# A graph network's kernel: the ranks of equal keys of the second sort, made in the neighbour-sum stage instead of the moments stage

## The chip, the cores and the metric

The kernel runs on one core of one Trainium2 chip. The metric is the time of one execution in microseconds on the device, as the median of several runs; beside it stands one execution under the hardware profiler.

## What is computed

A graph of 50000 nodes with 128 features each and 25000 edges goes through four layers, each ahead of it a layer norm with ReLU and each with a residual. What matters here is the first layer, and that the later ones take the edges in the order of their target:

```python
edge_index = jnp.stack([src, dst])
h = jnp.maximum(_layernorm(x, axis=-1), 0.0)
x = x + _L0_gnn_ref(h, ..., edge_index, batch0, 0)       # attention, segment_sum by src, batch norms, MLP
h = jnp.maximum(_layernorm(x, axis=-1), 0.0)
x = x + _L1_gnn_ref(h, edge_index, ...)                  # messages, segment_sum by dst
h = jnp.maximum(_layernorm(x, axis=-1), 0.0)
x = x + _L2_gnn_ref(h, edge_index)                       # hyperbolic messages, folded by dst
h = jnp.maximum(_layernorm(x, axis=-1), 0.0)
x = x + _L3_gnn_ref(h, edge_index, edge_weight, edge_attr_50, ...)   # filters, segment_sum by dst
```

The segment sums are made by sorting the edges by key on the chip, once by `src` and once by `dst`, so that edges of one node stand side by side.

## The kernel before, in words

The program is a row of stages. Each is a block of five instruction queues (TensorE, VectorE, ACT, GpSimd, SP for the DMAs), with semaphores between them and a barrier at its end. Nothing is scheduled by a tool: the order in each queue is written out by `each_phases`, which runs a list of (lag, function) over the chunks, in a ring of R = 4 buffers, the first and last rounds unrolled and the middle in a loop. In round c each function gets chunk c less its lag.

**The sort.** Keys are in 196 tiles of 128 edges. It is a counting sort in three steps.

- Counting (`KeyCounts`, in `first_norm` for `src` and in `sum_neighbours` for `dst`): for each tile two one-hot matrices on VectorE (lines 357, 358), multiplied on TensorE into a table of counts (line 350); at the end a scan gives the first place of each key (`dve_starts`).
- Placing (`KeyPlaces`, in its own stage `place_edges` for `src`, in `node_moments` for `dst`): in pairs of tiles, VectorE makes the one-hots again (`dve_hot`), TensorE transposes the high one (psH, line 449), ACT copies the table (line 468) and the transposed one-hot (line 470), TensorE adds the counts (line 350) and looks the tile's keys up in the table (`pe_look`, line 460), VectorE picks the base out of what was looked up (line 432). An edge's place is this base plus its **rank**: how many edges ahead of it in its tile have the same key. The rank is one VectorE instruction per tile (line 429): it compares the tile's keys, laid out along the row of each partition, with the partition's own key, and sums up under a lower triangle. `dve_place` adds the two (line 437), and GpSimd scatters the records by them (`pool_send`, line 1391).
- The row of keys comes by a DMA from SP (`sp_keys`, line 399), 256 keys to all 128 partitions, 128 KB for a pair, in a ring of four. The last, shorter pair has its own buffer (`sp_last_keys`, line 391), which GpSimd fills ahead (line 403).

**The neighbour-sum stage** (`sum_neighbours`) does three things side by side. GpSimd gathers the rows of h by the source-sorted edges, 196 gathers in 49 quads, and VectorE adds them up edge by edge (line 872), each add waiting for the one before by its semaphore. VectorE makes one-hots for the `dst` counts, four tiles ahead of each quad's adds. And all 98 chunks of h are loaded by SP (line 829), transposed (line 897) and multiplied on TensorE (lines 706, 708), copied out of PSUM by ACT (lines 843, 848) and stored as Y (line 833). TensorE's round c is count(c), turn(c - 1), product(c - 2); SP's is load(c), store(c - 4). The attend stage then follows.

**The moments stage** (`node_moments`) loads Y in 98 chunks (line 1198), turns each on TensorE in two halves (psT, line 1218), takes its statistics on VectorE (line 1245), copies it on ACT (line 1231) and stores it (line 1202). The placing of the `dst` sort lies between, one pair of tiles per chunk. TensorE's round c: update of the pair's first tile, look of the pair before's second, turn(c) first half, update of the second tile, look of the first, turn(c) second half. ACT's round: table and one-hot copies of the first tile, the copy `take` of chunk c - 2, copies of the second tile. The first half of turn(c) waits for that `take`. The orders of SP and VectorE in the moments stage, and that of VectorE in the neighbour-sum stage, are written so:

```python
                each_phases(sp, n, [(0, lambda c, u: places.sp_keys(sp, c, u)), (0, load), (4, store)], R)
...
                each_phases(dve, n, [(2, lambda c, u: places.dve_place(dve, c, u)), (0, lambda c, u: places.dve_hot(dve, c, u)),
                                     (1, measure), (1, lambda c, u: places.dve_look(dve, c, u))], R)
...
                each_pair(dve, [(0, hot, quads), (0, add, n)])
```

The whole of the functions that the change touches follows.

Of the kernel before, what the change touches and what calls it, by code (L numbers as in the profile page):

```python
# [7 lines left out]
P = 128  # L8
# [5 lines left out]
R = 4  # L14
# [5 lines left out]
LO = 196  # L20
# [183 lines left out]
class SortState:  # L204


    def __init__(self, stack, nc, s, name):
# [5 lines left out]
        self.starts = sb("starts", [P, HALVES * LO])  # L213

# [146 lines left out]
class KeyPlaces:  # L361


    def __init__(self, nc, st, k, s, hold, key, rec):
        self.nc, self.k, self.s, self.hold, self.key, self.rec = nc, k, s, hold, key, rec
        self.hot_hi, self.hot_lo = st.sb("hot_hi", [P, R, HI], BF16), st.sb("hot_lo", [P, R, LO], BF16)
        self.table, self.hotT = st.sb("table", [P, R, HALVES * LO]), st.sb("hotT", [P, R, HI])
        self.keys, self.last_keys = st.sb("keys", [P, R, 2 * P], I32), st.sb("last_keys", [P, 2 * P], I32)
        self.junk, self.junk2 = st.sb("junk", [P, 2, LO]), st.sb("junk2", [P, 2, P])
        self.rank, self.base = st.sb("rank", [P, 2, 2]), st.sb("base", [P, 2, 2])  # L370
        self.place = st.sb("place", [P, s.tiles], U32)
        self.count = st.ps("count", [P, HALVES * LO])
        self.look = [st.ps(f"look{i}", [P, LO]) for i in range(2)]
        self.psH = [st.ps(f"psH{i}", [P, HI], BF16) for i in range(2)]
        (self.blank, self.hot, self.updated, self.hotT_ps, self.copied, self.hotT_sb, self.ranked, self.looked, self.placed,
         self.sent, self.step, self.last_got) = (
            st.sem(x) for x in ("blank", "hot", "updated", "hotT_ps", "copied", "hotT_sb", "ranked", "looked", "placed",
                                "sent", "step", "last_got"))
# [23 lines left out]
    def pool_clear(self, pool):  # L402
        pool.memset(self.last_keys[:], self.s.N).then_inc(self.blank, 1)

# [15 lines left out]
    def dve_look(self, dve, c, u):  # L420
        nc = self.nc
        if isinstance(c, int) and c == self.pairs - 1:
            dve.wait_ge(self.last_got, 16)
        else:
            landed(dve, self.got, c, u)
        after(dve, self.placed, c - 1)
        for q in range(2):
            t, w = c * 2 + q, u % 2 * 2 + q
            nc.vector.scalar_tensor_tensor(self.junk2[:, q, :], self.keys_of(c, u, q), self.hold.key[:, bass.ds(t, 1)], self.k.lower[:],
                                           ALU.is_equal, ALU.mult, accum_out=self.rank[:, u % 2, q:q + 1]).then_inc(self.ranked, 1)  # L430
            dve.wait_ge(self.looked, t + 1)
            nc.vector.scalar_tensor_tensor(self.junk[:, q, :], self.look[q][:], 1.0, self.hot_lo[:, w, :],
                                           ALU.mult, ALU.mult, accum_out=self.base[:, u % 2, q:q + 1]).then_inc(self.ranked, 1)
# [21 lines left out]
    def pe_look(self, pe, c, u, q):  # L455
        t, w = c * 2 + q, u % 2 * 2 + q
        pe.wait_ge(self.hotT_sb, t + 1)
        after(pe, self.ranked, t * 2 - 2)
# [14 lines left out]
def place_edges(nc, k, s, hold, key, rec):  # L473
# [3 lines left out]
    with Stage(nc, f"place_{key.tensor.name}") as st:  # L477
        places = KeyPlaces(nc, st, k, s, hold, key, rec)
        with st.run() as block:

            @block.sync
            def _(sp):
                places.sp_last_keys(sp)
                each(sp, places.pairs, lambda c, u: places.sp_keys(sp, c, u), R)

            @block.gpsimd
            def _(pool):
                places.pool_clear(pool)
# [3 lines left out]
            def _(dve):  # L492
                each_phases(dve, places.pairs, [(2, lambda c, u: places.dve_place(dve, c, u)), (0, lambda c, u: places.dve_hot(dve, c, u)),
                                                (1, lambda c, u: places.dve_look(dve, c, u))], R)
# [307 lines left out]
def sum_neighbours(nc, k, s, plan, H, Y, mix, edges, carry, hold, key, other, weight, rec):  # L802
# [3 lines left out]
    with Stage(nc, "sum0") as st:  # L806
# [5 lines left out]
        counts = KeyCounts(nc, st, k, s, hold, key, other, weight, rec)  # L812
# [8 lines left out]
        with st.run() as block:  # L821

            @block.sync
            def _(sp):
# [9 lines left out]
                each_phases(sp, m, [load, (4, store)], R)  # L834
# [2202 lines left out]
```

## Time and profile before

| | |
|---|---|
| median of 3 runs | 5331.92 us (5328.84 to 5342.7) |
| the profiled execution | 5335.46 us |
| its span in the trace | 5333.7 us |
| TensorE matmuls busy | 3558.4 us, 67% |
| VectorE busy | 3761.2 us, 71% |
| ACT busy | 3062.3 us, 57% |
| GpSimd busy | 2893.8 us, 54% |
| DMA | 726.02 MB, mean 136 GB/s |
| a load or store of a chunk (h, Y) | 256 KB |
| a load of a pair's keys | 128 KB |

The span is the time from the first to the last instruction of the profiled execution, on one clock; every start in the rows below counts from its beginning. Shares of the whole span average over stages with different limits, so stages are read one at a time: the source sort's placing lies at about 280 to 535 us, the neighbour-sum stage at about 566 to 836 us, the moments stage at about 1632 to 1938 us. SPq is SP's queue, POOL is GpSimd, DVE is VectorE, PE is TensorE. "A <- B" behind an instruction's name is what it writes and what it reads; "[0.26 <- X]" is the time its engine sat idle before it and what ended that. VectorE's instructions overlap a little, so a cost is read from start to start.

### The profile page before, as it was taken

The page shows a single profiled execution, that of the slowest core. Times are in us where ns is not written, and L with a number is a line of the kernel's source. Part 1 is how long each engine was busy: PE and PEld are TensorE (multiplying, and loading weights), DVE is VectorE, ACT ScalarE, POOL GpSimd, SP SyncE. Part 2 cuts the span into 40 slices and gives each one's busy share as a digit, 9 for nine tenths or more (in the row PEclk, how much of TensorE's full clock was granted, in tenths as well). Part 3 has the DMA queues.
Part 4 walks back from the last instruction along what each step waited for, and adds up shares of the span by engine and source line. Part 5 has one row for each costly group of instructions (what it writes and reads, how often), then busy time and mean ns, then how long its engine had stood idle before and what let it go on. Part 6 is the DMA issues. An engine that isn't in the chain of part 4 may idle for free. (4 is left out here: it accounts for less than half of the span.)

```text
span 5333.7 us, 93546 instructions
## 1 busy us (share of the span) xinstructions
PE 3558.4 (67%) x18936; PEld 2422.2 (45%) x18936; DVE 3761.2 (71%) x15046; ACT 3062.3 (57%) x8922; POOL 2893.8 (54%) x2795
## 2 busy tenths in 40 slices
PE   3388587999998969999976777756000024447764
PEld 1166466999996744444454555533000001124432
DVE  7888557999997952222287777788488877758763
ACT  5765244555555644555497566655366655559752
POOL 0067674666665642222100777757777744477377
PEclk9999798999999989999999999988555556669987
DMA  5623582111116953333399899956222223332132
GB/s 168 212 60 49 177 250 80 32 30 31 30 30 162 219 140 90 92 91 91 101 399 359 284 311 309 314 172 181 69 74 76 76 89 121 115 95 69 39 89 66
DMA packets 525363, 726.02 MB, mean 136 GB/s; under 512 B 128660, under 2 KB 287892, under 8 KB 525176
## 3 DMA queue, kind: packets, MB, share of 16 engines
q1 hardware_dynamic: 434232, 578.41, 34.7%
q0 software_dynamic: 90944, 145.77, 10.5%
q14 instruction: 149, 1.22, 0.1%
q8 instruction: 38, 0.62, 0.1%
HBM read 411.36 MB, written 326.86 MB: 138 GB/s over the span
## 5 line engine op out<-in xcount | busy, mean ns | idle before, releaser
L1353 ACT ACTIVATE mlp_g<-mlp_psG,mlp_b 128x512 f32<-128x512 f32 x392 | 269.3, 687 | 332.1 <-PE mlp_psG L1329 331.6
L1368 DVE SCALAR_TENSOR_TENSOR mlp_u<-mlp_psU,mlp_b,mlp_t 128x512 f32<-128x512 f32 x98 | 73.6, 751 | 531.6 <-PE mlp_psU L1335 531.6
L1384 POOL DMA_INDIRECT mlp_attr_rows<-in_edge_attr,dst_edge x196 | 195.2, 996 | 457.9 <-DMA attr_sorted<-mlp_attr_rows 424.1
L1384 POOL DMA_INDIRECT edge_from_rows<-normed_stream,edge_twice x196 | 211.2, 1077 | 368.6 <-DVE edge_twice L1724 309.2
L1000 POOL DMA_INDIRECT attend_hs<-normed,attend_gidx x196 | 283.0, 1444 | 212.8 <-ACT attend_gidx L1082 178.5
L2548 PE MATMUL fold_psF<-dst_through,ones 128*128 128x1 f32 x2 | 0.6, 347 | 574.1 <-PEq L142 574.1
L1148 PE MATMUL attend_psM<-ident,attend_prod 128*128 128x128 f32 x3136 | 382.3, 275 | 0.8 <-DVE attend_prod L1070 0.8
L1148 PEld LDWEIGHTS attend_psM<-ident,attend_prod 128*128 128x128 f32 x3136 | 375.2, 192 | 3.6 <-DVE attend_prod L1070 1.4
L1329 PE MATMUL mlp_psG<-mlp_t,mlp_w 128*128 128x512 f32 x784 | 354.3, 595 | 13.1 <-ACT mlp_t L1347 13.1
L1335 PE MATMUL mlp_psU<-mlp_g,mlp_w 128*128 128x512 f32 x784 | 352.3, 592 | 0.0
L1391 POOL DMA_INDIRECT out<-fold_y,dst_last x196 | 194.2, 991 | 224.9 <-ACT fold_y L2516 172.3
L1391 POOL DMA_INDIRECT normed<-update_h,dst_last x196 | 204.8, 1045 | 114.6 <-ACT update_h L697 60.9
L2548 PEld LDWEIGHTS fold_psF<-dst_through,ones 128*128 128x128 f32 x2 | 0.5, 310 | 574.4 <-issue 574.4
L1008 POOL DMA_INDIRECT attended<-attend_y,attend_sidx x196 | 213.7, 1090 | 76.3 <-issue 57.0
L1391 POOL DMA_INDIRECT rec_dst<-dst_sort_recs,moments_place x196 | 191.3, 976 | 113.6 <-issue 73.4
L1027 DVE TENSOR_TENSOR attend_prod<-attend_qvk 128x1024 f32<-128x1024 f32 x196 | 238.5, 1217 | 11.3 <-ACT attend_qvk L1097 11.3
L1391 POOL DMA_INDIRECT out<-update_y,dst_last x196 | 198.2, 1011 | 83.5 <-issue 58.9
L1329 PEld LDWEIGHTS mlp_psG<-mlp_t,mlp_w 128*128 128x128 f32 x784 | 149.4, 191 | 201.7 <-issue 199.4
L1070 DVE TENSOR_TENSOR attend_prod<-attend_prob,attend_qvk 128x1024 f32<-128x1024 f32 x196 | 239.2, 1220 | 2.4 <-PE attend_psM L1148 2.2
L1384 POOL DMA_INDIRECT edge_rows<-normed_stream,dst_key x196 | 205.5, 1048 | 59.7 <-issue 59.7
L1032 DVE TENSOR_REDUCE attend_score<-attend_prod 128x64 f32<-128x1024 f32 x196 | 235.4, 1201 | 0.1
L2562 PE MATMUL fold_psY<-fold_xin,ident 128*128 128x512 f32 x98 | 92.9, 1047 | 213.1 <-DVE fold_res L2449 213.1
(590 smaller groups left out, 12993.0 us busy)
## 6 DMA issues: line engine op xcount, KB each, us to landing
normed_stream<-norm_xh SPq DMA_DIRECT2D x98, 512.0 KB, 4.7
edge_xh<-normed_stream SPq DMA_DIRECT2D x196, 256.0 KB, 6.0
norm_xin<-in_x SPq DMA_DIRECT2D x194, 256.0 KB
normed<-norm_h SPq DMA_DIRECT2D x98, 256.0 KB, 2.0
sum_h<-normed SPq DMA_DIRECT2D x98, 256.0 KB
attended<-sum_y SPq DMA_DIRECT2D x98, 256.0 KB
moments_y<-attended SPq DMA_DIRECT2D x98, 256.0 KB
mlp_out<-moments_turned SPq DMA_DIRECT2D x98, 256.0 KB
```

The source lines that it names most:

```text
L1000: pool.indirect_dma_start(out=hs[:, u, :], out_offset=None, in_=H, in_offset=bass.IndirectOffsetOnAxis(ap=gidx[:, u:u + 1], axis=0), bound ...
L1008: pool.indirect_dma_start(out=Y, out_offset=bass.IndirectOffsetOnAxis(ap=sidx[:, u:u + 1], axis=0), in_=y[:, u, :], in_offset=None, bounds ...
L1027: nc.vector.tensor_tensor(prod[:, u % 2].rearrange("p (h g d) -> p h g d", h=HEADS, g=HEADS), q4, k4, ALU.mult).then_inc(prod_done, 1)
L1032: nc.vector.tensor_reduce(score[:, u % (2 * G), :], prod[:, u % 2].rearrange("p (a d) -> p a d", d=DH), AX.X, ALU.add).then_inc(score_done, 1)
L1070: nc.vector.tensor_tensor(prod2[:, u % 2].rearrange("p g (h d) -> p g h d", h=HEADS), p4, v4, ALU.mult).then_inc(mix_done, 1)
L1148: last = nc.tensor.matmul(psM[v][:], prod2[:, v, g, :], k.ident[:], start=g == 0, stop=g == HEADS - 1)
L1329: nc.tensor.matmul(psG[m][:], w1[:, m * P:(m + 1) * P], t[:, u, :], start=True, stop=True).then_inc(G_ps, 1)
L1335: last = nc.tensor.matmul(psU[u % 2][:], w2[:, m, :], g[:, u % 2, m, :], start=m == 0, stop=m == M - 1)
L1353: nc.scalar.activation(g[:, u % 2, m, :], psG[m][:], ACT.Gelu, bias=b1[:, m:m + 1]).then_inc(G_sb, 1)
L1384: pool.indirect_dma_start(out=dst, out_offset=None, in_=table, in_offset=bass.IndirectOffsetOnAxis(ap=idx, axis=0), bounds_check=bound, oo ...
L1391: pool.indirect_dma_start(out=table, out_offset=bass.IndirectOffsetOnAxis(ap=idx, axis=0), in_=src, in_offset=None, bounds_check=bound, oo ...
L2562: nc.tensor.matmul(psY[i % 2][:], k.ident[:], xin[:, i % 2].rearrange("p j d -> p (j d)"), start=True, stop=False)
```

## The change

The rank becomes a class of its own, `KeyRanks`, with the key loads, the fill of the last buffer and the rank instruction. Its result is kept for all 196 tiles in a new tile `hold.rank` of the sort's state. For the source sort the class is used in the same stage as before, with both ranks of a pair now ahead of both lookups. For the `dst` sort it is used in the neighbour-sum stage: SP loads a pair's keys ahead of each load of h, GpSimd fills the last buffer ahead of the gathers, VectorE makes four ranks between the one-hots and the adds of each quad. The moments stage keeps only the placing.

```diff
 class SortState:
...
+        self.rank = sb("rank", [P, s.tiles])
...
+class KeyRanks:
...
+        self.keys, self.last_keys = st.sb("keys", [P, R, 2 * P], I32), st.sb("last_keys", [P, 2 * P], I32)
+        self.junk = st.sb("rank_junk", [P, 4, P])
...
     def sp_keys(self, sp, c, u):
         if isinstance(c, int) and c == self.pairs - 1:
             return
-        after(sp, self.ranked, 4 * (c - R + 1))
+        after(sp, self.ranked, 2 * (c - R + 1))
...
+    def dve_rank(self, dve, c, u):
+        if isinstance(c, int) and c == self.pairs - 1:
+            dve.wait_ge(self.last_got, 16)
+        else:
+            landed(dve, self.got, c, u)
+        after(dve, self.ranked, 2 * (c - 1))
+        for q in range(2):
+            t = c * 2 + q
+            self.nc.vector.scalar_tensor_tensor(self.junk[:, u % 2 * 2 + q, :], self.keys_of(c, u, q), self.hold.key[:, bass.ds(t, 1)],
+                                                self.k.lower[:], ALU.is_equal, ALU.mult,
+                                                accum_out=self.hold.rank[:, bass.ds(t, 1)]).then_inc(self.ranked, 1)
...
     def dve_look(self, dve, c, u):
         nc = self.nc
-        if isinstance(c, int) and c == self.pairs - 1:
-            dve.wait_ge(self.last_got, 16)
-        else:
-            landed(dve, self.got, c, u)
         after(dve, self.placed, c - 1)
         for q in range(2):
             t, w = c * 2 + q, u % 2 * 2 + q
-            nc.vector.scalar_tensor_tensor(self.junk2[:, q, :], self.keys_of(c, u, q), self.hold.key[:, bass.ds(t, 1)], self.k.lower[:],
-                                           ALU.is_equal, ALU.mult, accum_out=self.rank[:, u % 2, q:q + 1]).then_inc(self.ranked, 1)
             dve.wait_ge(self.looked, t + 1)
...
     def dve_place(self, dve, c, u):
-        dve.wait_ge(self.ranked, 4 * c + 4)
-        self.nc.vector.tensor_tensor(self.place[:, bass.ds(c * 2, 2)], self.rank[:, u % 2, :], self.base[:, u % 2, :],
+        dve.wait_ge(self.based, 2 * c + 2)
+        self.nc.vector.tensor_tensor(self.place[:, bass.ds(c * 2, 2)], self.hold.rank[:, bass.ds(c * 2, 2)], self.base[:, u % 2, :],
                                      ALU.add).then_inc(self.placed, 1)
...
 def sum_neighbours(nc, k, s, plan, H, Y, mix, edges, carry, hold, key, other, weight, rec):
...
-                each_phases(sp, m, [load, (4, store)], R)
+                ranks.sp_last_keys(sp)
+                each_phases(sp, m, [(0, lambda c, u: ranks.sp_keys(sp, c, u)), (0, load), (4, store)], R)
...
                 counts.pool_clear(pool)
+                ranks.pool_clear(pool)
...
+                def rank(c, u):
+                    for q in range(2):
+                        last = isinstance(c, int) and 2 * c + q == ranks.pairs - 1
+                        ranks.dve_rank(dve, ranks.pairs - 1 if last else c * 2 + q, u % 2 * 2 + q)
-                each_pair(dve, [(0, hot, quads), (0, add, n)])
+                each_pair(dve, [(0, hot, quads), (0, rank, quads), (0, add, n)])
...
 def node_moments(nc, k, s, Y, U, g1, be1, scale, offset, hold, key, rec):
...
-                places.sp_last_keys(sp)
...
-                each_phases(sp, n, [(0, lambda c, u: places.sp_keys(sp, c, u)), (0, load), (4, store)], R)
+                each_phases(sp, n, [load, (4, store)], R)
...
-                places.pool_clear(pool)
                 places.pool_send(pool)
```

On VectorE in the loop of the neighbour-sum stage, from a quad's last one-hots to its first adds, this stood before (ISA and REGISTER_ALU are waits and register work):

```order
L357 TENSOR_SCALAR sum_hot_hi<-dst_sort_iota,dst_sort_high 128x256
L358 REGISTER_ALU
L358 TENSOR_SCALAR sum_hot_lo<-dst_sort_iota,dst_sort_low 128x196
L646 ISA
L872 ISA
L872 REGISTER_ALU
L872 SCALAR_TENSOR_TENSOR edges<-edges,src_same,sum_rows 128x128
L872 ISA
L872 SCALAR_TENSOR_TENSOR edges<-edges,src_same,sum_rows 128x128
```

and now:

```order
L359 TENSOR_SCALAR sum_hot_lo<-dst_sort_iota,dst_sort_low 128x196
L662 ISA
L67 ISA
L404 ISA
L404 SCALAR_TENSOR_TENSOR sum_rank_junk,dst_sort_rank<-sum_keys,dst_sort_key,lower 128x128
L404 ISA
L404 SCALAR_TENSOR_TENSOR sum_rank_junk,dst_sort_rank<-sum_keys,dst_sort_key,lower 128x128
L404 ISA
L404 SCALAR_TENSOR_TENSOR sum_rank_junk,dst_sort_rank<-sum_keys,dst_sort_key,lower 128x128
L404 ISA
L404 SCALAR_TENSOR_TENSOR sum_rank_junk,dst_sort_rank<-sum_keys,dst_sort_key,lower 128x128
L662 ISA
```

Four ranks, each with a wait or register instruction ahead of it, have come between the one-hots and the adds; L646 and L662 are the wait for landed transfers, before and after.

On SP's queue in the same loop, one chunk before:

```order
L829 ISA
L829 DMA sum_h<-normed 128x512
L833 ISA
L833 DMA attended<-sum_y 128x512
L67 REGISTER_ALU
```

and now:

```order
L390 ISA
L390 DMA sum_keys<-in_dst 128x256
L845 ISA
L845 DMA sum_h<-normed 128x512
L849 ISA
L849 DMA attended<-sum_y 128x512
L67 ISA
```

The key load of the chunk's pair stands ahead of the load of h, and thus behind the store of Y of the round before, with its wait.

In the moments stage VectorE's last unrolled rounds read, from one place to the next, before:

```order
L437 TENSOR_TENSOR moments_place<-moments_rank,moments_base 128x2
L357 TENSOR_SCALAR moments_hot_hi<-dst_sort_iota,dst_sort_high 128x256
L358 TENSOR_SCALAR moments_hot_lo<-dst_sort_iota,dst_sort_low 128x196
L357 TENSOR_SCALAR moments_hot_hi<-dst_sort_iota,dst_sort_high 128x256
L358 TENSOR_SCALAR moments_hot_lo<-dst_sort_iota,dst_sort_low 128x196
L1245 BN_STATS moments_stats<-moments_psT 128x6
L429 SCALAR_TENSOR_TENSOR moments_junk,moments_rank<-moments_keys,dst_sort_key,lower 128x128
L432 SCALAR_TENSOR_TENSOR moments_junk,moments_base<-moments_look,moments_hot_lo 128x196
L429 SCALAR_TENSOR_TENSOR moments_junk,moments_rank<-moments_keys,dst_sort_key,lower 128x128
L432 SCALAR_TENSOR_TENSOR moments_junk,moments_base<-moments_look,moments_hot_lo 128x196
L437 TENSOR_TENSOR moments_place<-moments_rank,moments_base 128x2
```

and now:

```order
L453 TENSOR_TENSOR moments_place<-dst_sort_rank,moments_base 128x2
L358 TENSOR_SCALAR moments_hot_hi<-dst_sort_iota,dst_sort_high 128x256
L359 TENSOR_SCALAR moments_hot_lo<-dst_sort_iota,dst_sort_low 128x196
L358 TENSOR_SCALAR moments_hot_hi<-dst_sort_iota,dst_sort_high 128x256
L359 TENSOR_SCALAR moments_hot_lo<-dst_sort_iota,dst_sort_low 128x196
L1266 BN_STATS moments_stats<-moments_psT 128x6
L448 SCALAR_TENSOR_TENSOR moments_junk,moments_base<-moments_look,moments_hot_lo 128x196 x2
L453 TENSOR_TENSOR moments_place<-dst_sort_rank,moments_base 128x2
```

The two ranks (L429) are gone; the place reads dst_sort_rank.

## Rows read from the trace of the kernel before

**Rows 1.** Busy time by windows: stretch, length, each engine's us, clock, DMA share, GB/s

```profile
585.00:830.00 245.00, 203.49 (x1638) 172.39 (x1637) 146.95 (x579) 112.59 (x192) 184.96 (x184) 0.96 0.80 251
1643.00:1932.00 289.00, 262.90 (x1932) 212.57 (x1930) 265.38 (x1347) 196.11 (x482) 187.44 (x192) 1.00 0.90 216
```

**Rows 2.** Tile view of sum_rows: ns shortest/median/longest, first and last start us

```profile
L1384 POOL DMA_INDIRECT sum_rows<-normed,src_other x196: 992/997/1115, 568.5 to 824.7; - x196
```

**Rows 3.** Waits view, sum stage, 585 to 835 us: total us, times, longest

```profile
DVE edges L872 <- DMA sum_rows<-normed,src_other: 58.1, 39, 4.0
```

**Rows 4.** Timeline of VectorE, one quad: start, length us, instruction, idle before it

```profile
704.92 0.29 DVE L357 TENSOR_SCALAR sum_hot_hi<-dst_sort_iota,dst_sort_high 128x256 bf16<-128x256 f16 x1 [0.26 <-DVE edges L872]
...
707.66 0.35 DVE L872 SCALAR_TENSOR_TENSOR edges<-edges,src_same,sum_rows 128x128 f32 x1 [1.14 <-DMA sum_rows<-normed,src_other]
...
709.84 0.29 DVE L357 TENSOR_SCALAR sum_hot_hi<-dst_sort_iota,dst_sort_high 128x256 bf16<-128x256 f16 x1 [0.26 <-DVE edges L872]
```

**Rows 5.** The same timeline, first and last quad of the sum stage

```profile
582.83 0.29 DVE L357 TENSOR_SCALAR sum_hot_hi<-dst_sort_iota,dst_sort_high 128x256 bf16<-128x256 f16 x1
...
824.50 0.29 DVE L357 TENSOR_SCALAR sum_hot_hi<-dst_sort_iota,dst_sort_high 128x256 bf16<-128x256 f16 x1 [0.22 <-DVE edges L872]
...
828.58 0.74 DVE L872 SCALAR_TENSOR_TENSOR edges<-edges,src_same,sum_rows 128x128 f32<-128x128 f32 x2 [2.41 <-DMA sum_rows<-normed,src_other]
```

**Rows 6.** Tile view of moments_place, the places of the moments stage

```profile
L437 DVE TENSOR_TENSOR moments_place<-moments_rank,moments_base x98: 160/160/164, 1643.1 to 1933.8; 128x2 f32 x88, 128x2 uint32<-128x2 f32 x10
```

**Rows 7.** Timeline of VectorE, one pair in the loop of the moments stage

```profile
1800.13 0.16 DVE L437 TENSOR_TENSOR moments_place<-moments_rank,moments_base 128x2 f32 x1
...
1801.74 0.34 DVE L429 SCALAR_TENSOR_TENSOR moments_junk<-moments_keys,dst_sort_key,lower 128x128 f32<-128x128 int32 x1
...
1802.00 0.36 DVE L432 SCALAR_TENSOR_TENSOR moments_junk<-moments_look,moments_hot_lo 128x196 f32<-128x196 f32 x1
...
1802.28 0.41 DVE L429 SCALAR_TENSOR_TENSOR moments_junk<-moments_keys,dst_sort_key,lower 128x128 f32<-128x128 int32 x1
1802.62 0.08 DVE L429 DVE_READ_ACCUMULATOR moments_junk<-moments_keys,dst_sort_key,lower 128x1 f32 x1
...
1803.12 0.16 DVE L437 TENSOR_TENSOR moments_place<-moments_rank,moments_base 128x2 f32 x1
```

**Rows 8.** Timeline of GpSimd in the source sort's stage, 439 to 450 us

```profile
439.46 0.97 POOL L1391 DMA_INDIRECT rec_src<-src_sort_recs,place_in_src_place  x1 [0.30 <-DVE place_in_src_place L437]
...
449.68 0.97 POOL L1391 DMA_INDIRECT rec_src<-src_sort_recs,place_in_src_place  x1 [0.30 <-DVE place_in_src_place L437]
```

**Rows 9.** Timeline of TensorE in the moments stage ahead of the loop

```profile
1649.94 0.28 PE L449 MATMUL moments_psH<-ident,moments_hot_hi 128*128 128x128 bf16 x2
...
1651.26 0.41 PE L1218 MATMUL moments_psT<-ident,moments_y 128*128 128x128 f32 x2 [0.18 <-ACT moments_turned L1231]
...
1652.69 0.28 PE L449 MATMUL moments_psH<-ident,moments_hot_hi 128*128 128x128 bf16 x2
```

**Rows 10.** Waits of the moments stage, 1650 to 1930 us

```profile
PEld moments_psT L1218 <- DMA moments_y<-attended: 12.6, 18, 1.5
```

**Rows 11.** Timeline of SP's queue in the sum stage, the same quad

```profile
708.75 0.35 SPq L833 DMA_DIRECT2D attended<-sum_y  x1
709.37 0.34 SPq L829 DMA_DIRECT2D sum_h<-normed  x1
```

**Rows 12.** Timeline of SP's queue and VectorE, start of the source sort's stage

```profile
279.90 0.34 SPq L391 DMA_DIRECT2D place_in_src_last_keys<-in_src  x1
280.29 8.83 SPq L399 DMA_DIRECT2D place_in_src_keys<-in_src  x6
...
283.79 0.35 DVE L429 SCALAR_TENSOR_TENSOR place_in_src_junk<-place_in_src_keys,src_sort_key,lower 128x128 f32<-128x128 int32 x1 [2.04 <-DMA place_in_src_keys<-in_src]
```

**Rows 13.** SP's queue and TensorE, a late y load of the moments stage

```profile
1855.22 0.33 SPq L1198 DMA_DIRECT2D moments_y<-attended  x1
...
1863.72 0.44 PE L1218 MATMUL moments_psT<-ident,moments_y 128*128 128x128 f32 x2 [1.08 <-DMA moments_y<-attended]
```

More of the change, by code:

```diff
@@ L358, in one_hots, with __init__ @@
     return nc.vector.tensor_scalar(low, hold.iota[:, 0:LO], hold.low[:, bass.ds(t, 1)], None, ALU.is_equal)
[L361 to L367, printed above, removed]
-        self.keys, self.last_keys = st.sb("keys", [P, R, 2 * P], I32), st.sb("last_keys", [P, 2 * P], I32)
[L369 to L378, printed above, removed]
+class KeyRanks:
+    def __init__(self, nc, st, k, s, hold, key):
+        self.nc, self.k, self.s, self.hold, self.key = nc, k, s, hold, key
+        self.keys, self.last_keys = st.sb("keys", [P, R, 2 * P], I32), st.sb("last_keys", [P, 2 * P], I32)
+        self.junk = st.sb("rank_junk", [P, 4, P])
+        self.blank, self.last_got, self.ranked = (st.sem(x) for x in ("blank", "last_got", "ranked"))
         self.got = [st.sem(f"keys_got{i}") for i in range(R)]
@@ L403, in pool_clear, with __init__ @@
         pool.memset(self.last_keys[:], self.s.N).then_inc(self.blank, 1)
+    def dve_rank(self, dve, c, u):
[9 more added lines that the diff above has]
+                                                accum_out=self.hold.rank[:, bass.ds(t, 1)]).then_inc(self.ranked, 1)
+class KeyPlaces:
+    def __init__(self, nc, st, k, s, hold, key, rec):
+        self.nc, self.k, self.s, self.hold, self.key, self.rec = nc, k, s, hold, key, rec
+        self.hot_hi, self.hot_lo = st.sb("hot_hi", [P, R, HI], BF16), st.sb("hot_lo", [P, R, LO], BF16)
+        self.table, self.hotT = st.sb("table", [P, R, HALVES * LO]), st.sb("hotT", [P, R, HI])
+        self.junk, self.base = st.sb("junk", [P, 2, LO]), st.sb("base", [P, 2, 2])
+        self.place = st.sb("place", [P, s.tiles], U32)
+        self.count = st.ps("count", [P, HALVES * LO])
+        self.look = [st.ps(f"look{i}", [P, LO]) for i in range(2)]
+        self.psH = [st.ps(f"psH{i}", [P, HI], BF16) for i in range(2)]
+        (self.hot, self.updated, self.hotT_ps, self.copied, self.hotT_sb, self.based, self.looked, self.placed,
+         self.sent, self.step) = (
+            st.sem(x) for x in ("hot", "updated", "hotT_ps", "copied", "hotT_sb", "based", "looked", "placed", "sent", "step"))
+        self.pairs = s.tiles // 2
+        assert s.tiles % 2 == 0
     def pool_send(self, pool):
@@ L457, in pe_look @@
         pe.wait_ge(self.hotT_sb, t + 1)
-        after(pe, self.ranked, t * 2 - 2)
+        after(pe, self.based, t - 1)
         for b in range(HALVES):
@@ L477, in place_edges @@
     with Stage(nc, f"place_{key.tensor.name}") as st:
-        places = KeyPlaces(nc, st, k, s, hold, key, rec)
+        places, ranks = KeyPlaces(nc, st, k, s, hold, key, rec), KeyRanks(nc, st, k, s, hold, key)
         with st.run() as block:
@@ L482, in _ @@
             def _(sp):
-                places.sp_last_keys(sp)
-                each(sp, places.pairs, lambda c, u: places.sp_keys(sp, c, u), R)
+                ranks.sp_last_keys(sp)
+                each(sp, ranks.pairs, lambda c, u: ranks.sp_keys(sp, c, u), R)
             @block.gpsimd
             def _(pool):
-                places.pool_clear(pool)
+                ranks.pool_clear(pool)
                 places.pool_send(pool)
@@ L811, in sum_neighbours @@
         got = [st.sem(f"got{i}") for i in range(R)]
-        counts = KeyCounts(nc, st, k, s, hold, key, other, weight, rec)
+        counts, ranks = KeyCounts(nc, st, k, s, hold, key, other, weight, rec), KeyRanks(nc, st, k, s, hold, key)
         h, y = st.sb("h", [P, R, J, D]), st.sb("y", [P, R, J, D])
@@ L833, in store @@
                     sp.dma_start(rows(Y, c), y[:, u]).then_inc(ys[u], 16)
-                each_phases(sp, m, [load, (4, store)], R)
+                ranks.sp_last_keys(sp)
+                each_phases(sp, m, [(0, lambda c, u: ranks.sp_keys(sp, c, u)), (0, load), (4, store)], R)
                 counts.sp_end(sp)
@@ L853, in _ @@
                 counts.pool_clear(pool)
+                ranks.pool_clear(pool)
                 bound = pool.to_reg(s.NP - 1)
```

6 lines of the change are left out of this document (2 added, 4 removed).

## The prediction

> **What bounds the kernel now.** The program is a row of stages with a barrier between them, so I cut the trace at the two stages that the change touches and leave the others alone. The table by windows [rows 1] shows them. In the neighbour-sum stage VectorE is busy 147 of 245 us, TensorE 203, GpSimd 185, and the DMA engines 80% of the time. In the moments stage VectorE is busy 265 of 289 us, TensorE 263, ACT 196, and the DMA engines 90%. So the first has room on VectorE and the second has none.
>
> The pace of the sum stage comes from GpSimd. Its 196 gathers start from 568.5 to 824.7 us, one in 1.314 us, so 5.26 us for the four of a quad [rows 2]. VectorE works in quads too: eight one-hots, then four adds chained by their own semaphore. The waits view [rows 3] gives it 58.1 us of waiting for gathered rows, and one quad in the timeline [rows 4] shows where that is: between the one-hots and the first add. From the first quad's one-hots (582.83) to the 49th's (824.50) it takes 241.7 us [rows 5], 5.035 us a quad. That is less than GpSimd's 5.26, since VectorE starts late and catches up.
>
> The moments stage makes 98 pairs of places from 1643.1 to 1933.8 us, 3.00 us a pair [rows 6]. In the loop VectorE runs 1800.13 to 1803.12 without a gap [rows 7]: it is the bound.
>
> **The moments stage after the change.** Two ranks leave each pair. By starts they take 1801.74 to 1802.00 (0.26) and 1802.28 to 1802.62 (0.34) [rows 7], 0.60 us, so VectorE alone could do a pair in 2.39 us. Who is late next? GpSimd issues two scatters a pair; in the source sort's stage, where it sets the pace, eight scatters take from 439.46 to 449.68 [rows 8], 2.56 us a pair. TensorE is later. In the part of this stage ahead of the loop, where it doesn't wait for the one-hots, its pair takes 1649.94 to 1652.69 [rows 9], 2.75 us. Half a pair there runs from the transposes at 1649.94 to the turn at 1651.26: that turn waits for ACT's copy (the row names moments_turned), and ACT does it only behind the cast of the one-hots that TensorE has just turned. This wait is in the order of ACT and TensorE and doesn't shrink when VectorE gets faster. So I take 2.76 us a pair: 97 steps are 267.7 us instead of 290.7, a gain of 23.0. The last chunk's ranks stand ahead of the last place (0.6 us), and the first y load no longer stands behind two key loads on SP's queue (about 0.9 us): 1.5 more. SP's queue also gets shorter: today a key load waits for VectorE ahead of each y load. TensorE waits for y 18 times, 12.6 us [rows 10]; part of it sits in the 3.00 average and should go, part may stay, and I take 2.5 us off the gain for it. **Moments: -22 us.** Bounds: -16, if all of the stalls that make 3.00 out of the loop's 2.99 and the peeled 2.75 stay; -44, if the ACT wait falls away and GpSimd's 2.56 decides (97 x 0.44 + 1.5).
>
> **The sum stage after the change.** Added are 196 ranks on VectorE, 97 loads of 128 KB on SP's queue, one load of the last keys, and one fill of 0.3 us on GpSimd ahead of the first gather. Of a mean quad today VectorE's own work is 5.035 less its waits, (58.1 - 2.4)/48 = 1.16, that is 3.87 us. (The 2.4 is the last quad's, past the 49th one-hots [rows 5].) Four ranks by the two starts above are 1.04 to 1.36 us; with two more waits for semaphores I take 1.3. VectorE then needs 5.17 us of GpSimd's 5.26: the slack is used up to the last tenth, but hardly overrun. Alone this moves the 49th one-hots by 48 x (5.17 - 5.035) = 6 us.
>
> The added wait matters more. A rank waits for its keys. SP issues, in this order, keys(c), h(c), store(c - 4), and the store waits for ACT's copy of Y, thus for TensorE, thus for the one-hots. For the second pair of quad k the keys stand behind the store of chunk 2k - 4, and that one follows from the one-hots of quad k - 1. The rows give its delay: one-hots start at 704.92 [rows 4], the store is issued at 708.75 and SP's next load at 709.37 [rows 11], that is 4.45 us. Then the load takes a latency L, the two ranks 0.6, and the four adds up to the next one-hots 2.2 (707.66 to 709.84 [rows 4]). So two quads take at least 7.25 + L, one takes 3.63 + L/2, and above L = 3.27 us the keys set the pace and not GpSimd. Queued behind the waiting rank on VectorE are the adds of its quad and the next one-hots; for these wait TensorE, ACT, the stores, and in the end the gathers.
>
> No row shows L in this stage. The nearest is the first key load of the source sort, on quiet queues with one smaller load ahead: issued 280.29, rank starts 283.79 [rows 12], L = 3.5. The far end is a y load of the moments stage, issued 1855.22, three loads ahead of its use, for which TensorE waits until 1863.72 [rows 13]: 8.5 us, with stores and keys around it. I take 3.5, since it is the same kind of load and here too one transfer stands just ahead; the gathers beside it make it more, the 0.3 us that separate it from no effect are small. A quad then takes 5.38 us, and the one-hots of quad 49 come 48 x (5.38 - 5.035) = 16.6 us later; with the fill 17. What follows them is unchanged: the last quad's ranks fit into the 2.41 us for which its adds wait anyway [rows 5]. **Sum: +17 us.** Bounds: 0, if ranks take 0.26 and L is small; +135 for L = 8.5, far out.
>
> On the latency a rule speaks against my reading. The Trainium skill, "DMA: Bandwidth & Descriptors", section "Anatomy of one DMA", fits a transfer as about 2.0 us plus its bytes over 436 KB per us, by an estimate 2.3 us for 128 KB. By that rule no rank would wait, and the sum stage would lose 6 us and not 17. The row shows 3.5, so the trace does not agree on this load; the page's fit is of the other descriptor path.
>
> In the source sort's own stage both ranks now come ahead of both lookups. VectorE has the same instructions, and GpSimd's 2.56 us a pair hides the shift: 0, and if that cover were gone at most one rank, 0.3 us a pair. The place now reads a wider rank tile: 0.
>
> **Sum.** The profiled execution took 5335.46 us, 1.8 outside its span. -22 + 17 = -5 gives 5330.5; the median of the runs shown is 3.5 below that execution, so 5327 us. Two runs of this kernel can hardly be told apart under 0.3%, 16 us.
>
> **Rivals.**
> (1) The keys are always in time. For it: 3.27 us is near 3.5. Then the sum stage loses 6 us by VectorE, -22 + 6 = -16: 5316, at the border of faster.
> (2) The order of ACT and TensorE is not the bound, and moments falls to GpSimd's pace: -44, with the sum's +17 a time of 5305. For it: TensorE is busy 2.7 of 3 us only with its waits for one-hots; against it: rows 9, where the turn waits for ACT with VectorE not in its way.
> (3) The other side: late keys. The sum stage moves four transfers of 256 KB and four gathers in a quad, at 80% of the DMA engines; the keys add two of 128 KB, and in the moments stage, which carries them now, the engines are 90% busy at only 216 GB/s [rows 1]. So the queues fill and L grows. It decides slower from L = 4.6 on (3.63 + 2.3 = 5.93, +43, with -22 about +21, 5353); at L = 5.2 it is +57 - 22 = +35, 5367. Against it: under today's load the last gather is issued at 824.7 [rows 2] and its rows are added at 828.58 [rows 5], 3.9 us with GpSimd's own work in it.
> (4) The change doesn't do what it says, since VectorE becomes the bound in the sum stage: if a rank takes its whole 0.34 us and the 0.08 of its accumulator's read [rows 7] one after the other, a quad takes 3.87 + 1.68 = 5.55, +25 - 22 = +3, 5335. Part of "same".
>
> **Chances.** My forecast and (4) together 0.42, all of it within 0.3%; (1) 0.13, of it 0.08 faster and 0.05 same; (2) 0.20, faster; (3) 0.25, slower. Faster 0.28, same 0.47, slower 0.25. The range takes from 5302, (2) with the sum stage at +14, to 5367, (3) at L = 5.2; the likeliest case's own range is 5316 to 5345.
>
> **What would show it.** Right: in the moments stage places 2.76 us apart, VectorE with idle time ahead of its lookups or moments_stats, the turn still waiting for moments_turned; in the sum stage one-hots of quad 49 some 17 us later, VectorE's 58.1 us of waiting for rows mostly gone, and a new wait for sum_keys in front of every second rank, a few tenths long. Wrong: places 2.56 us apart (the ACT step); no wait for sum_keys (the latency step); waits of over 1 us for sum_keys and a DMA share near 1 (rival 3); ranks over 0.4 us apart (rival 4).

## The result, and the profile after

| | before | after |
|---|---|---|
| median of 5 runs | 5332.98 us | 5367.94 us |
| spread | 5328.84 to 5342.7 | 5355.48 to 5372.76 |
| profiled execution, its span | 5335.46, 5333.7 | 5372.76, 5371.0 |
| sum stage, first to last one-hot | 582.8 to 825.7 | 581.7 to 889.9 |
| moments stage, first to last place | 1643.1 to 1933.8 | 1703.8 to 1970.6 |

The change makes the kernel slower: after over before is 1.0058, 95% interval 1.0041 to 1.0074, that is 22 to 39 us. The forecast was 5327, its range ended at 5367, and the median lies just outside. The sign is that of rival 3.

The two stages answer for all of it. The first load of the attention stage behind the sum stage (timeline of SP's queue, before and after) comes 63.4 us later:

```profile
836.49 0.34 SPq L983 DMA_DIRECT2D attend_wqv<-in_L_gnn_wq  x1
```
```profile
899.93 0.34 SPq L1006 DMA_DIRECT2D attend_wqv<-in_L_gnn_wq  x1
```

From the moments stage's start to the first load of the stage behind it takes 288.1 us where it took 314.3: 26.2 less. Together +37.2, and the spans differ by 37.3; the attention stage between them takes about 795 us in both traces, and everything after them 3388.

The windows of the changed kernel for the two stages (stretch, length, busy us of PE, PEld, VectorE, ACT, GpSimd, clock, DMA share, GB/s), to be read against [rows 1]:

```profile
585.00:885.00 300.00, 209.66 (x1544) 183.62 (x1590) 192.26 (x935) 109.30 (x187) 183.86 (x184) 0.89 0.75 240
1705.00:1970.00 265.00, 248.41 (x1922) 215.60 (x1920) 217.51 (x958) 195.35 (x480) 187.65 (x193) 1.00 0.80 189
```

In the sum stage nothing is full: VectorE 192 of 300 us, GpSimd 184, the DMA engines 75% where they were 80%. The pace is set here by a loop of waits. The tile views say which steps stretched: one-hots, gathers, places and the moments stage's scatters, each with shortest/median/longest ns and first and last start. [rows 2] and [rows 6] have gathers and places before; the first line here has the one-hots before.

```profile
L357 DVE TENSOR_SCALAR sum_hot_hi<-dst_sort_iota,dst_sort_high x196: 267/284/510, 582.8 to 825.7; 128x256 bf16<-128x256 f16 x196
```
```profile
L358 DVE TENSOR_SCALAR sum_hot_hi<-dst_sort_iota,dst_sort_high x196: 267/283/527, 581.7 to 889.9; 128x256 bf16<-128x256 f16 x196
```
```profile
L1405 POOL DMA_INDIRECT sum_rows<-normed,src_other x196: 991/997/1122, 568.5 to 872.3; - x196
```
```profile
L453 DVE TENSOR_TENSOR moments_place<-dst_sort_rank,moments_base x98: 160/161/232, 1703.8 to 1970.6; 128x2 f32 x88, 128x2 uint32<-128x2 f32 x10
```

A gather is as quick as before (997 ns), but the last one is issued 48 us later. The waits view of the changed kernel, 585 to 885 us, answers to [rows 3]:

```profile
DVE sum_rank_junk L404 <- DMA sum_keys<-in_dst: 68.8, 31, 4.2
POOL sum_rows L1405 <- issue: 56.3, 165, 3.4
POOL sum_rows L1405 <- DVE edges L890: 48.5, 19, 3.7
```

No line for gathered rows is left. VectorE waits for keys instead, 31 times in this stretch, 2.2 us a time, and GpSimd waits for VectorE's adds, 48.5 us where that was 5.8. The bound has moved from GpSimd to the arrival of the keys. Two quads of the timeline, VectorE first, then SP's queue over the same stretch:

```profile
689.51 0.29 DVE L358 TENSOR_SCALAR sum_hot_hi<-dst_sort_iota,dst_sort_high 128x256 bf16<-128x256 f16 x1 [0.26 <-DVE edges L890]
...
694.31 0.29 DVE L358 TENSOR_SCALAR sum_hot_hi<-dst_sort_iota,dst_sort_high 128x256 bf16<-128x256 f16 x1 [0.26 <-DVE edges L890]
...
696.16 0.35 DVE L404 SCALAR_TENSOR_TENSOR sum_rank_junk<-sum_keys,dst_sort_key,lower 128x128 f32<-128x128 int32 x1
700.64 0.35 DVE L404 SCALAR_TENSOR_TENSOR sum_rank_junk<-sum_keys,dst_sort_key,lower 128x128 f32<-128x128 int32 x1 [4.12 <-DMA sum_keys<-in_dst]
700.91 0.35 DVE L404 SCALAR_TENSOR_TENSOR sum_rank_junk<-sum_keys,dst_sort_key,lower 128x128 f32<-128x128 int32 x1
701.19 0.35 DVE L890 SCALAR_TENSOR_TENSOR edges<-edges,src_same,sum_rows 128x128 f32 x1
...
703.34 0.29 DVE L358 TENSOR_SCALAR sum_hot_hi<-dst_sort_iota,dst_sort_high 128x256 bf16<-128x256 f16 x1 [0.26 <-DVE edges L890]
```
```profile
694.62 0.36 SPq L849 DMA_DIRECT2D attended<-sum_y  x1
695.26 0.33 SPq L390 DMA_DIRECT2D sum_keys<-in_dst  x1
695.79 0.34 SPq L845 DMA_DIRECT2D sum_h<-normed  x1
...
701.07 0.33 SPq L390 DMA_DIRECT2D sum_keys<-in_dst  x1
701.63 0.54 SPq L845 DMA_DIRECT2D sum_h<-normed  x1
708.37 0.35 SPq L849 DMA_DIRECT2D attended<-sum_y  x1
```

Here is the loop that the prediction described, closed. One-hots of quad k - 1 at 689.51; the store that follows from them at 694.62; the keys behind it at 695.26, 5.75 us after the one-hots; they land for the rank at 700.64, 5.38 us later; ranks and adds, and the one-hots of quad k + 1 at 703.34, another 2.70. Two quads take 13.83 us. The keys of quad k's first pair, issued behind the store before, are in time (the rank at 696.16 waits for nothing), so the wait stands ahead of the second pair, as forecast. SP's queue then does nothing from 701.63 to 708.37, since the next store needs the late quad's one-hots.

All such waits can be measured like this. The 97 key loads of the stage are in the trace in their order, so each waiting rank can be set against its own load and the one-hots of the quad before. The means in us, beside the prediction:

| | one-hots to key issue | issue to rank (L) | rank to next one-hots | two quads |
|---|---|---|---|---|
| predicted | 4.45 | 3.5 | 2.8 | 10.75 |
| after, 32 waits | 5.26 | 4.83 | 2.76 | 12.85 |

L is 3.94 us in the shortest of them and 5.9 in the longest. Over the stage a quad takes 6.40 us where it took 5.035 and 5.38 was forecast.

The first column hides two groups, and TensorE's granted clock parts them. TensorE's counts, transposes and product stand between the one-hots and the store. Here they are in the quad above, below the window in which they ran (columns as in the windows above); then the same steps in the quad of the kernel before from which 4.45 us was read:

```profile
689.60:693.00 3.40, 2.96 (x15) 2.71 (x16) 3.24 (x18) 0.59 (x1) 2.32 (x3) 0.50 0.70 258
```
```profile
690.04 0.88 PE L351 MATMUL sum_count<-sum_hot_lo,sum_hot_hi 128*128 128x196 bf16 x4 [4.27 <-DVE sum_hot_lo L359]
690.71 1.06 PE L920 MATMUL sum_psH<-ident,sum_h 128*128 128x128 f32 x4
691.57 1.75 PE L722 MATMUL sum_psY<-mix_w,sum_hT 128*128 128x128 f32 x8
```
```profile
706.09 0.60 PE L897 MATMUL sum_psH<-ident,sum_h 128*128 128x128 f32 x4
706.53 1.06 PE L706 MATMUL sum_psY<-mix_w,sum_hT 128*128 128x128 f32 x8
```

TensorE had stood idle for 4.27 us, because VectorE was waiting for keys, and it then worked at a granted clock of 0.50: the transposes take 1.06 us for 0.60, the product 1.75 for 1.06. In the kernel before the clock was 1.00 over that quad. Of the 32 waits, 19 have a stretch at 0.50 between the one-hots and the key issue, and their delay is 5.71 us on average (5.19 to 6.10); in the 13 at full clock it is 4.59 (4.35 to 5.02). In the kernel before, too, the few delays with such a stretch are among the longer ones. So a wait for keys, by idling TensorE, seems to lengthen the delay in front of the next one; the step from idling to the clock is read from these traces, and no run tests it by itself.

In the moments stage the forecast held. TensorE and ACT in the changed kernel's loop:

```profile
1801.45 0.37 ACT L486 CAST moments_hotT<-moments_psH 128x256 f32<-128x256 bf16 x1 [0.46 <-PE moments_psH L465]
1801.72 0.59 ACT L1252 COPY moments_turned<-moments_psT 128x512 f32<-128x512 f32 x1
...
1802.45 0.41 PE L1239 MATMUL moments_psT<-ident,moments_y 128*128 128x128 f32 x2 [0.18 <-ACT moments_turned L1252]
```

The turn waits for ACT's copy, and the copy stands behind the cast: the order read off [rows 9] is now the loop's. In the waits view, 1710 to 1960 us, TensorE waits for that copy 68 times, VectorE waits for the turned Y 87 times, and the waits for y of [rows 10] are gone:

```profile
DVE moments_stats L1266 <- PE moments_psT L1239: 24.4, 87, 0.5
PE moments_psT L1239 <- ACT moments_turned L1252: 12.4, 68, 0.2
```

### The profile page after: what moved, and what is told of

It reads as the page before. It is cut to its first block and busy times, and to the rows that moved or that the text cites. A ratio compares the mean times of both kernels' runs of the same rounds, so it can differ in the third digit from the quotient of the medians.

```text
span 5371.0 us, 93503 instructions
## 1 busy us (share of the span) xinstructions
PE 3557.8 (66%) x18877; PEld 2444.7 (46%) x18936; DVE 3766.2 (70%) x15046; ACT 3062.9 (57%) x8922; POOL 2888.4 (54%) x2795
## 5 line engine op out<-in xcount | busy, mean ns | idle before, releaser
L1405 POOL DMA_INDIRECT sum_rows<-normed,src_other x196 | 196.7, 1003 | 108.2 <-issue 59.8
```

The lines of the kernel that those rows point to most:

```text
L1405: pool.indirect_dma_start(out=dst, out_offset=None, in_=table, in_offset=bass.IndirectOffsetOnAxis(ap=idx, axis=0), bounds_check=bound, oo ...
```

## Experiments

Two theories of the sum stage stood at the start. **A**: the loop above, which a different order on SP's queue would open with nothing else changed. **B**: the added traffic of 12.7 MB (97 loads of 128 KB) fills the queues, as rival 3 had it, and any order would pay. A third reading was that the ranks themselves cost VectorE more than forecast. Ratios are to the kernel before in the runs made beside each experiment, with 95% intervals. Its median there was 5333.65 us beside four of them (two rounds, both of the extra ranks, ACT's copy in the changed kernel) and 5330.0 beside the other four.

### Keys issued two rounds earlier

The changed kernel with the loads of h and the stores two rounds later against the keys. Same loads, same buffers.

```diff
-                each_phases(sp, m, [(0, lambda c, u: ranks.sp_keys(sp, c, u)), (0, load), (4, store)], R)
+                each_phases(sp, m, [(0, lambda c, u: ranks.sp_keys(sp, c, u)), (2, load), (6, store)], R)
```

> The changed kernel with one edit: SP issues each pair's keys two rounds ahead of h and Y of the same round, in the same ring of four. Theory A (the keys' latency stands in a loop of two quads: one-hots, store of Y, key load behind it, second pair of ranks): the keys now have a whole quad more, the waits of VectorE for sum_keys (71.9 us in the changed kernel) fall under 10 us, the 49 quads' one-hots take 245 to 260 us instead of 307, and the time is 5305 to 5325 us. Theory B (the DMA queues are full with the keys, whenever they are issued): the stage stays over 290 us and the time over 5350 us.

Measured: 5311.38 us, ratio 0.9955 (0.9938 to 0.9972), faster than both kernels. Waits of VectorE in its sum stage, 585 to 885 us, its one-hots, and its windows:

```profile
DVE edges L890 <- DMA sum_rows<-normed,src_other: 11.2, 14, 1.4
DVE sum_rank_junk L404 <- DMA sum_keys<-in_dst: 0.4, 2, 0.2
```
```profile
L358 DVE TENSOR_SCALAR sum_hot_hi<-dst_sort_iota,dst_sort_high x196: 266/281/537, 580.8 to 828.8; 128x256 bf16<-128x256 f16 x196
```
```profile
585.00:830.00 245.00, 200.49 (x1614) 163.94 (x1615) 195.17 (x956) 110.67 (x189) 185.53 (x183) 0.98 0.93 302
```

The one-hots take 248.0 us from first to last instead of 308.2. The wait for keys is gone and a little of the wait for gathered rows is back: GpSimd and VectorE set the pace again, as in the kernel before. It moves 302 GB/s at a DMA share of 0.93, more than the changed kernel's 240 at 0.75, and isn't slowed by it. This is A, and against B.

### Keys issued one round earlier

A smaller dose: `(1, load), (5, store)`.

> The changed kernel with the key loads of the sum stage issued one round (one pair) earlier among SyncE's issues; the same loads, the same buffers. Theory A (the loop from the ranks of one quad over SyncE's store and key load to the ranks of the next sets the pace): a key load no longer stands behind the last store of the quad before, and gets one to two us of the 5.4 us it needs; the quads fall from 6.4 us to between 5.3 and 5.9, VectorE waits for keys in a few dozen places by under 2 us, and the time lies between that of two rounds and that of the change: 5311 to 5340. Theory B (the added 12 MB keep the queues full): no gain, within 0.3% of 5368.

Measured: 5307.88 us, ratio 0.9959 (0.9944 to 0.9975): 3 us below the lower end of what was expected, and no different from two rounds. VectorE's waits, 585 to 830 us:

```profile
DVE edges L890 <- DMA sum_rows<-normed,src_other: 6.6, 11, 1.2
DVE sum_rank_junk L404 <- DMA sum_keys<-in_dst: 5.1, 9, 1.2
```

Nine waits are left, 5.1 us in all, and the quads are down to 5.14 us (582.4 to 830.2 for the one-hots). In these nine a key load takes a median of 5.0 us from issue to rank. So the loads that are waited for didn't get quicker; most are now asked for in time. One round was enough, because the quads are then at the pace that GpSimd and VectorE allow.

### Four more ranks a quad, without and with the loads

Both are the kernel before with ranks of a kind added to its sum stage, four a quad at the same place, results into a scratch tile. They use the last keys, which are resident. In the second, the key loads of the change are issued too, into twice the buffers, and VectorE waits only for the load of two quads earlier.

```diff
+    def dve_rank(self, dve, c, u):
+        dve.wait_ge(self.last_got, 16)
...
+            self.nc.vector.scalar_tensor_tensor(self.junk[:, u % 2 * 2 + q, :], self.last_keys[:, q * P:(q + 1) * P], self.hold.key[:, bass.ds(t, 1)],
...
-                each_pair(dve, [(0, hot, quads), (0, add, n)])
+                each_pair(dve, [(0, hot, quads), (0, rank, quads), (0, add, n)])
```

> The kernel before, with four more ranks in every quad of the neighbour-sum stage, on one resident buffer of keys and into a scratch tile: VectorE's part of the change by itself, no key loads in this stage. Outputs are as before. Theory A: VectorE needs 5.17 us of a quad, the stage grows by 3 to 10 us, time 5336 to 5343 us. Rival (VectorE is the new bound): over 20 us more.

> As the run with extra ranks, and SP also loads every pair's keys at the place where the changed kernel loads them, into eight buffers; no rank reads them, and VectorE waits only for the load of two quads before. So the DMA traffic is there and the wait for the newest keys is not. Theory A: at most 15 us over the kernel before, 5338 to 5350 us. Theory B (full queues): as much as in the changed kernel, about 60 us over the kernel before, 5390 us.

Measured: 5335.98 us, ratio 1.0006 (0.9997 to 1.0016), and 5336.45, ratio 1.0005 (0.9996 to 1.0015): the first at the lower end of what was expected, the second some 1.5 us below it. The tile view of the one-hots and the windows, first without the loads, then with them:

```profile
L357 DVE TENSOR_SCALAR sum_hot_hi<-dst_sort_iota,dst_sort_high x196: 268/281/536, 581.8 to 828.3; 128x256 bf16<-128x256 f16 x196
```
```profile
585.00:830.00 245.00, 200.27 (x1613) 165.11 (x1613) 196.29 (x960) 111.02 (x190) 186.06 (x183) 0.97 0.79 250
```
```profile
L357 DVE TENSOR_SCALAR sum_hot_hi<-dst_sort_iota,dst_sort_high x196: 266/281/534, 582.4 to 829.1; 128x256 bf16<-128x256 f16 x196
```
```profile
585.00:830.00 245.00, 199.79 (x1614) 165.11 (x1613) 195.11 (x959) 111.05 (x190) 185.93 (x184) 0.97 0.91 300
```

The ranks add 50 us to VectorE's busy time (147 to 196) and 3.6 us to the stage (242.9 to 246.5). The loads add 50 GB/s, lift the DMA share from 0.79 to 0.91, and add 0.2 us. B and the third reading fall: the work and the bytes cost 3.8 us of the stage, and the rest of its 65 comes from the wait that ties them together.

### No loads of h

Is L = 4.8 us the key load's own time, or does it come from the traffic around it? In this one the changed kernel keeps its order on SP's queue but loads h for the first four chunks only, so what it computes is not the reference's result.

```diff
                 def load(c, u):
+                    if not (isinstance(c, int) and c < R):
+                        return
...
-                    landed(pe, hl, c, u)
+                    if isinstance(c, int) and c < R:
+                        landed(pe, hl, c, u)
```

> The changed kernel, whose sum stage loads rows of h for the first four pairs only and turns these again and again, so 25 MB of loads are left out there (the rows it stores are those of the first pairs). SyncE's order of key loads and stores is that of the change. Theory A, with the wait of 5.4 us from issue to landing being time spent behind the store and the h load that SyncE issues just ahead: a key load lands in 3.3 to 4.2 us, the quads fall to 5.3 to 5.6 us, the stage to 255 to 270 us, and the whole to 5318 to 5335. If a key load takes 5.4 us by itself (128 descriptors that read 1 KB each), quads stay at 6.2 to 6.4 us and the time within 0.3% of 5368.

Measured: 5339.91 us, ratio 1.0021 (1.0011 to 1.0031). VectorE's wait for keys, 585 to 880 us, the one-hots and the window:

```profile
DVE sum_rank_junk L404 <- DMA sum_keys<-in_dst: 40.3, 29, 3.1
```
```profile
L358 DVE TENSOR_SCALAR sum_hot_hi<-dst_sort_iota,dst_sort_high x196: 266/281/534, 582.3 to 858.9; 128x256 bf16<-128x256 f16 x196
```
```profile
585.00:855.00 270.00, 195.81 (x1537) 171.25 (x1581) 192.70 (x938) 108.80 (x186) 185.21 (x184) 0.94 0.65 179
```

Read as in the table above, its 29 waits give 4.71 + 4.0 + 2.79 us, 11.53 for two quads. L fell as expected, from 4.83 to 4.0, so some 0.8 us of it is the h loads'; it stays above the 3.5 of [rows 12], with stores and gathers still around it. But the stage took 276.6 us where 255 to 270 was expected, and the whole 5 us more than the upper end. Quads of 5.3 to 5.6 us with L at 3.3 to 4.2 leave some 4.2 to 4.5 us for the delay, and that is 4.71. TensorE's clock parts it here as well: 5.35 us in the 11 waits with a stretch at 0.50 in the delay, 4.32 in the 18 without.

### ACT's copy earlier, in the changed kernel and in the one before

The forecast for the moments stage rested on the order of ACT's copies. In these, the copy of the turned rows comes between ACT's two operations for the first tile; nothing else changes.

```diff
-                each_phases(act, n, [(0, lambda c, u: places.act_copies(act, c, u, 0)), (2, take),
+                each_phases(act, n, [(0, lambda c, u: places.act_table(act, c, u, 0)), (2, take),
+                                     (0, lambda c, u: places.act_turned(act, c, u, 0)),
                                      (0, lambda c, u: places.act_copies(act, c, u, 1))], R)
```

> The changed kernel, with ACT's order in the moments stage edited: the copy of the turned chunk stands between the table copy and the one-hot cast of the pair's first tile, not behind both. If the order of ACT and TensorE sets the 2.75 us a pair there, the turn no longer waits for the copy, a pair falls to GpSimd's 2.56 us and the kernel gains 15 to 19 us on the changed one (5350 us). If GpSimd or VectorE set it, nothing changes.

> The kernel before, with ScalarE's order in the moments stage changed as in the run above and nothing else. There VectorE is the bound (3.00 us a pair, its own work with the ranks), so the order of ScalarE's copies should be worth under 3 us: within 0.3% of 5333. If the order of ScalarE and TensorE were what bounds the pair already before, it would be faster by 10 us or more.

Measured in the changed kernel: 5352.61 us, ratio 1.0036 (1.0023 to 1.005), where the change alone has 1.0058. Measured in the kernel before: 5329.59 us, ratio 0.9998 (0.9989 to 1.0008). Both medians are where they were expected. The places and scatters of the first, then the places of the second:

```profile
L453 DVE TENSOR_TENSOR moments_place<-dst_sort_rank,moments_base x98: 160/161/222, 1698.3 to 1944.6; 128x2 f32 x88, 128x2 uint32<-128x2 f32 x10
...
L1420 POOL DMA_INDIRECT rec_dst<-dst_sort_recs,moments_place x196: 971/973/996, 1699.3 to 1954.8; - x196
```
```profile
L437 DVE TENSOR_TENSOR moments_place<-moments_rank,moments_base x98: 160/160/164, 1640.5 to 1926.6; 128x2 f32 x88, 128x2 uint32<-128x2 f32 x10
```

With the ranks gone from VectorE, the order was worth 0.21 us a pair (2.75 to 2.54); with the ranks there, 0.05 (3.00 to 2.95), nothing that the times show. So ACT's order was the bound after the change, as read from [rows 9], and VectorE before it. At 2.54 the places outrun GpSimd: the last scatter comes 10.2 us after the last place, where it was 2.3 us after it, and at 2.62 us a pair GpSimd is the next bound. From the stage's start to the next stage's first load it is 275.5 us instead of 288.1, so 12.6 of the 20.5 us saved on the places are kept, less than the 15 to 19 that were expected of the edit. (The other part of the 15 us between the two medians isn't this edit's: in the profiled runs of the two the sum stages, with the same code, differ by 6 us, and what lies behind the moments stage by 9.)

### Both repairs

The keys two rounds early, and the edit of ACT's order above: the copy of the turned rows of Y comes before the cast of the first tile's one-hots. (The expectation names the one-hots' copy as the one moved ahead; it is the other.)

> Both repairs together: key loads two rounds early in the sum stage, and in the moments stage ScalarE's copy of the turned one-hots of the first tile ahead of its other copies. If they act in different stages they add: the moments stage went from 288 to 276 us with the second alone, the sum stage by 61 us with the first, so 5311 less 12 to 15: 5295 to 5302. If GpSimd's scatters at 2.54 us a pair are the bound of the moments stage, its last scatters trail, and 5 to 8 us of it are kept: not under 5293.

Measured: 5295.9 us, ratio 0.9933 (0.9913 to 0.9954), within what was expected. Its places and scatters:

```profile
L453 DVE TENSOR_TENSOR moments_place<-dst_sort_rank,moments_base x98: 160/160/215, 1644.3 to 1891.6; 128x2 f32 x88, 128x2 uint32<-128x2 f32 x10
...
L1420 POOL DMA_INDIRECT rec_dst<-dst_sort_recs,moments_place x196: 969/972/1022, 1645.3 to 1902.4; - x196
```

The moments stage starts at 1635.2 us and the next at 1912.4, 277.1 us. It is the fastest version of the study: 34 us under the kernel before and 72 under the change as it was made.

## Why the prediction was wrong

- **Moments stage, -22 us: right.** 2.75 us a pair measured against 2.76, 266.8 us from first to last place against 267.7, bound by the wait that was named. The stage as a whole gave 26.2, and the waits for y went entirely: the 2.5 us put aside for them weren't needed. Rival 2's pace of 2.56 came only when ACT's order was changed too, and then the stage gained 12.6 us more where the rival had 22.
- **Ranks on VectorE, 1.3 us a quad: close.** In the changed kernel four ranks take 704.88 to 705.99, 1.11 us, and with no wait for keys a quad goes from 5.035 to 5.11 us: 3.6 us on the stage where 6 was forecast. Rival 4 falls. So does rival 1 in the change as made, though with one round of lead its condition all but holds, at 5308 us where it had 5316.
- **The loop through SP's queue: the mechanism right, two of its terms too small.** Two quads were put at 4.45 + L + 2.8. The last term held (2.76). **The step that failed is "I take 3.5".** L was read from one load at a stage's start, on quiet queues, and is 4.83 on average here and 3.94 at the least. That is 1.33 us for two quads, 48 x 0.67 = 32 us for the stage. The second mis-sized term is the delay of 4.45 from one-hots to key load, read from one quad of the kernel before; it is 5.26 in the waits that count: 0.81 us, 19 us. Together 51; the one-hots were late by 48 us more than forecast (65 where 17 stood). L was taken at 3.5 although the text said that the gathers would make it more; and with the h loads left out L is 0.8 us shorter, so the h loads count as well.
- **What stretched the delay** was not tested by a run of its own: by the traces it is mostly TensorE's clock, a term that the prediction left out. In the kernel before the store comes 3.7 to 3.9 us after the one-hots in most quads. In the change 19 of the 32 delays hold a stretch at a granted clock of 0.50 and are 1.12 us longer than the rest; by an estimate that is 19/32 x 1.12 = 0.66 of the 0.81 us, some 16 of the 19 us. The other 0.14 us is what the 13 delays at full clock have over 4.45. The h loads have a smaller part: without them the delays at full clock fall from 4.59 to 4.32.
- **Rival 3: the right sign and nearly the right time, by half of its reason.** L is indeed larger, and slower from 4.6 on was right. But its cause was full queues, with a DMA share near 1 as the sign. The share was 0.75, lower than before, and the runs at 0.91 and 0.93 lost nothing. The loads that a rank waited for take near 5 us in either order (a median of 5.0 with one round of lead); what decides is whether the loop has to wait for it.
- **The rule of the Trainium skill**, "DMA: Bandwidth & Descriptors", section "Anatomy of one DMA", gave by an estimate 2.3 us for this load. The shortest load of keys that a rank waited for in the sum stage took 3.94 us here and 3.46 with the h loads left out, so the traces don't agree with it for this load. Had the sum gone by it, the miss would have been larger.
- **The range** reached its upper end by L = 5.2 with the delay kept at 4.45. It varied one term of a loop that has two, both of them read once, L on lighter queues than the changed kernel's and the delay with TensorE at full clock.

## What to carry to other kernels

When a step with its own load is put into a loop, look at what stands ahead of that load on its queue: here a store that follows from the loop's own results, so the load's whole latency entered the loop. Bytes and instructions of the same size moved the last one-hots by 3.8 us when nothing waited for them, and by 65 when the loop did; issuing the same load one round earlier, a change of two numbers, turned a loss of 0.6% into a gain of 0.4%. A latency in such a sum should be taken from loads under the traffic of that stage, and every term of the loop should be varied, not one. A wait also changes what stands around it: the engines that it leaves idle, here TensorE with its clock, can make the rest of the loop longer.

## What the runs showed of the hardware

The same stage ran at 302 GB/s with the DMA engines 93% busy in 248 us, and at 240 GB/s and 75% in 308 us. A lower DMA share was here the sign of a latency that had become the bound, and not of room. A load of 128 KB of keys to all partitions took 3.5 us on quiet queues, 4.0 us among stores and gathers (mean of the 29 that were waited for), and 4.8 us with the loads of h as well (mean of 32). After 4.27 us of idleness TensorE worked at a granted clock of 0.50, and four transposes and eight products took 1.06 and 1.75 us where they took 0.60 and 1.06 at 1.00; in the changed kernel the clock stood at 0.50 for a stretch in 19 of the 32 delays ahead of late keys.
